# Three stages of a fused Mamba, attention and spectral-filter kernel: order of work at two beginnings, TensorE products of ones, and the direction in which a filter is read

### Which function is being tuned?

```python
# layer 1: Mamba forwards (f) and backwards (b), GroupNorm, SiLU
def _mamba_dir(x, ...):                      # 128 inner channels, 16 states
    xp, z = split(x @ W_in)
    xc = silu(xprev * conv_w[:, 0] + xp * conv_w[:, 1] + conv_b)
    dt_r, Bc, Cc = split(xc @ W_x)
    dt = softplus(dt_r @ W_dt + b_dt)
    h = exp(dt * A) * h + (dt * xc) * Bc     # scan over 1024 positions
    return ((h . Cc) + D * xc) * silu(z) @ W_out
x = silu(groupnorm(y_f + y_b)) + x
# layer 2: causal attention with one head of 64
t = t + softmax(causal(q k^T / 8)) v         # q, k, v from layernorm(t)
# layer 3: 4 experts of 16 spectral filters on lengths 1024, 512, 256, 128
U_plus, U_minus = causal convolutions of layernorm(t) with phi[:, k]
out = sum over experts of weight * (U_plus M_plus + U_minus M_minus + 3 taps)
```

### What does the change do?

At the start, VectorE fills a 128x256 tile with ones and TensorE multiplies it nine times, before it waits for the first tokens. The three small loads for the expert weights are issued ahead of the remaining tokens, and their arithmetic on VectorE and ScalarE is done before the first step size. In the first Mamba unit the gate projection of the next unit moves from state 0 to state 3. In attention, the transposed scores, exponentials and value products of batch 0's first four blocks are placed between its row scores; the last batch's GroupNorm SiLU on ScalarE moves behind them, into slot 0, and the residual on GpSimd behind the weighing of the expert matrices. In the filter stage the Hankel rows are 528 words apart, are read with a step of +1, and the results are written to PSUM with the order reversed.

```diff
+HANKEL_ROW = 528
+WARM = 9
...
+        ones = sb("ones", [128, 256])
...
+                for j, name in enumerate(("log_weights", "gumbel")):
+                    sp.dma_start(e.logits[:, j, :], ...).then_inc(e.logits_in, 16)
+                sp.dma_start(e.sigma[:, :], ...).then_inc(e.logits_in, 16)
                 load_x(1, B, x_in)
...
                             if s == Y_LAG:
                                 if s in turned(not ahead):
                                     turn_drive(u, s, not ahead)
+                                if first and i == 0:
+                                    pe.wait_ge(first_in[1], FIRST[1])
+                                    pe.wait_ge(w_conv_ready, 2)
+                                    scanned(u, WIDE_SHARED[0])
+                                    gate_in(v, j, bv)
...
+                pe.wait_ge(ones_ready, 1)
+                for _ in range(WARM):
+                    nc.tensor.matmul(ps_d[:, 0:256], ones[:, 0:128], ones[:, :], start=True, stop=True)
                 pe.wait_ge(consts, CONSTS)
...
                             if s == 0:
-                                take_z(v, j, first=first and i == 0)
-                                shared_decay_of(u, i, WIDE_SHARED[0], z_taken, v)
                                 if first and i == 0:
+                                    shared_decay_of(u, i, WIDE_SHARED[0], dtx_t_ready, 3)
                                     scale_drive(0, TURNED_STATES[0])
+                                else:
+                                    take_z(v, j)
+                                    shared_decay_of(u, i, WIDE_SHARED[0], z_taken, v)
...
-                            if first and i == 0 and s in (0, 3):
-                                (expert_logits if s == 0 else expert_weights)(nc, dve, e)
...
+                nc.vector.memset(ones[:, :], 1.0).then_inc(ones_ready, 1)
...
+                expert_logits(nc, dve, e)
+                expert_weights(nc, dve, e)
                 dve.wait_ge(exp_ready, 1)
...
@@ attention, TensorE
                 scores(0, 6, 8)
-                normed(1)
+                scores_t(0, 0)
+                scores_t(0, 1)
                 scores(0, 8, 10)
                 maxima(0, 2, rows=2, back=0)
+                normed(1)
+                attend(0, 0)
+                scores_t(0, 2)
                 scores(0, 10, 12)
+                attend(0, 1)
+                scores_t(0, 3)
                 queries(1)
-                scores_t(0, 0)
-                scores_t(0, 1)
+                maxima(0, 3, rows=3, back=0)
+                attend(0, 2)
+                scores_t(0, 4)
                 keys(1)
-                maxima(0, 3, rows=3, back=0)
-                for b in range(B):
+                attend(0, 3)
+                scores_t(0, 5)
+                values(1)
+                slot(0, begun=4)
+                for b in range(1, B):
                     slot(b)
...
@@ attention, ScalarE
+                        if b == 0 and n == 6:
+                            norm_silu(nc, act, g, B - 1)
+                            nc.scalar.preload_act_table_set("natural_log_exp_and_others")
...
@@ filters, TensorE
-                    row = H + 2
+                    row = HANKEL_ROW
...
-                            out = ps_conv[source][:, half, :, 2 * HEAD - n:]
+                            out = ps_conv[source][:, half, :, 2 * HEAD - n:][:, :, ::-1]
...
-                                rows = bass.AP(hankel, dp * row + H - 1 + first - lo,
-                                               [[4 * row, 128], [2 * row + shift, 2], [-1, n]])
+                                rows = bass.AP(hankel, dp * row + H + first - lo - n,
+                                               [[4 * row, 128], [2 * row + shift, 2], [1, n]])
```

More of the change, by code:

```diff
@@ L189, in norm_silu @@
                          bias=g.gn[:, 5:6]).then_inc(g.act_ready, 1)
-TOKEN_NORM = 4
+TOKEN_NORM = 5
 def mamba_stage(nc, ins, a, g, e, x1):
@@ L262, in mamba_stage @@
             dt_psum_ready abs_ready exp_ready ln_ready relu_ready dt_ready dtx_ready dtx_kept gated_ready
-            out_ready a_log_ready one_plus_ready minus_one_ready dt_summed share_ready share_decay skip_ready minus_ready z_kept sum_step
-            dtx_turned dtx_t_ready drive_t_ready drive_turned tok_psum tok_ready ln_step ln_sq ln_rstd xn_ready
+            out_ready a_log_ready one_plus_ready minus_one_ready dt_summed share_ready share_decay skip_ready minus_ready z_kept sum_step ones_ready
+            dtx_turned dtx_t_ready drive_t_ready drive_turned tok_psum tok_ready ln_step ln_rstd xn_ready
             xnt_psum xnt_ready q_psum q_high_ready q_ready k_psum k_high_ready k_ready v_psum v_ready"""
@@ L269, in mamba_stage @@
          dt_psum_ready, abs_ready, exp_ready, ln_ready, relu_ready, dt_ready, dtx_ready, dtx_kept,
-         gated_ready, out_ready, a_log_ready, one_plus_ready, minus_one_ready, dt_summed, share_ready, share_decay, skip_ready, minus_ready, z_kept, sum_step,
+         gated_ready, out_ready, a_log_ready, one_plus_ready, minus_one_ready, dt_summed, share_ready, share_decay, skip_ready, minus_ready, z_kept, sum_step, ones_ready,
          dtx_turned, dtx_t_ready, drive_t_ready, drive_turned,
-         tok_psum, tok_ready, ln_step, ln_sq,
+         tok_psum, tok_ready, ln_step,
          ln_rstd, xn_ready, xnt_psum, xnt_ready, q_psum, q_high_ready, q_ready, k_psum, k_high_ready,
@@ L358, in _ @@
                 sp.dma_start(g.cols[:, :], ins["gn_cols"]).then_inc(weights_in, 16)
+                for j, name in enumerate(("log_weights", "gumbel")):
+                    sp.dma_start(e.logits[:, j, :], bass.AP(ins[name].tensor, 0, [[0, 128], [1, EXPERTS]])
+                                 ).then_inc(e.logits_in, 16)
+                sp.dma_start(e.sigma[:, :], bass.AP(ins["sigma"].tensor, 0, [[0, 128], [1, FILTERS]])
+                             ).then_inc(e.logits_in, 16)
                 load_x(1, B, x_in)
@@ L365, in _ @@
                 sp.dma_start(a.wv[:, :], ins["Wv"]).then_inc(a.weights_in, 16)
[L366 to L370, removed]
                 def store_rows(u, i):
@@ L623, in batch @@
                             if ahead:
[L624 to L628, removed]
+                                if s == 0 and not (first and i == 0):
+                                    if first:
                                         pe.wait_ge(x_in, X_LOADS)
@@ L822, in square @@
                     act.wait_ge(ln_step, 2)
-                    nc.scalar.activation(sq, cen, ACT.Square).then_inc(ln_sq, 1)
+                    nc.scalar.activation(sq, cen, ACT.Square).then_inc(ln_step, 1)
                 def norm_x():
@@ L892, in batch @@
                                     act.wait_ge(z_kept, 1)
-                                    nc.scalar.activation(gate[0][:, :], gate[0][:, :], ACT.Silu).then_inc(gate_ready, 1)
                                 if first or i == 1:
                                     skip_in(u, i)
+                                if first and i == 0:
+                                    scale_drive(u, 7)
+                                    take_z(v, j, first=True)
+                                    nc.scalar.activation(gate[0][:, :], gate[0][:, :], ACT.Silu).then_inc(gate_ready, 1)
                                 silu_gate(v, j)
@@ L906, in batch @@
                                 shared_decay_of(u, i, WIDE_SHARED[1], xc_ready, v + 1)
[L907 to L910, removed]
                             if s == 5:
-                                scale_drive(u, 7)
+                                if not (first and i == 0):
+                                    scale_drive(u, 7)
                                 decay_of(u, i, 7)
@@ L928, in batch @@
                                 take_dt(v, j)
+                                if first and i == 0:
+                                    act.wait_ge(consts, CONSTS)
+                                    nc.scalar.activation(a.ident_r[:, :], ident[:, :], ACT.Copy).then_inc(a.idents, 1)
+                                    nc.scalar.activation(a.ident_bf[:, :], ident[:, :], ACT.Copy).then_inc(a.idents, 1)
                             if s == 14:
@@ L942, in _ @@
                 nc.scalar.preload_act_table_set("natural_log_exp_and_others")
+                act.wait_ge(e.w_step, 2)
+                nc.scalar.activation(e.w[:, 2, :], e.w[:, 0, :], ACT.Exp,
+                                     bias=e.w[:, 1, 0:1]).then_inc(e.softmax_ready, 1)
                 take_low(0, 0)
@@ L1032, in spread_x @@
                 def spread_x():
-                    dve.wait_ge(ln_sq, 1)
+                    dve.wait_ge(ln_step, 3)
                     nc.vector.tensor_reduce(a.small[:, 1, :], sq, AX.X, ALU.add).then_inc(ln_step, 1)
-                    dve.wait_ge(ln_step, 3)
+                    dve.wait_ge(ln_step, 4)
                     nc.vector.tensor_scalar(a.small[:, 1, :], a.small[:, 1, :], 1.0 / C, LN_EPS,
@@ L1203, in _ @@
```

(39 more changed lines are left out.)

### What did one profiled run look like?

The page is one execution under the profiler, slowest core; times in us unless marked ns, Lnnn a source line. Parts: engine busy times, 40 slices in busy tenths (PEclk is TensorE's granted clock), DMA queues, the critical chain, the costliest instruction groups (busy, mean ns, idle before and its releaser), DMA issues. The chain is left out here.

```text
span 932.8 us, 10940 instructions
## 1 busy us (share of the span) xinstructions
PE 834.6 (89%) x3234; PEld 509.9 (55%) x3234; DVE 684.4 (73%) x742; ACT 589.0 (63%) x937; POOL 538.5 (58%) x368
## 2 busy tenths in 40 slices
PE   4399898979998898975987999989999999999997
PEld 1244343434443443433334555557888888888886
DVE  1799899998999899998945555646566665565665
ACT  4677779877795788876515446556555554555554
POOL 4568888889998798896846954312222211212220
PEclk9689899999999899997987999999999999999999
DMA  7759788688859788694709700002243443242432
GB/s 173 278 184 317 272 273 316 260 312 293 298 199 365 253 282 306 234 354 168 267 0 152 147 1 1 1 1 84 97 135 101 125 126 100 91 132 93 135 103 78
DMA packets 72470, 165.67 MB, mean 178 GB/s; under 512 B 24194, under 2 KB 25236, under 8 KB 72420
## 3 DMA queue, kind: packets, MB, share of 16 engines
q1 hardware_dynamic: 72436, 165.27, 54.6%
HBM read 162.99 MB, written 2.26 MB: 177 GB/s over the span
## 5 line engine op out<-in xcount | busy, mean ns | idle before, releaser
L476 POOL TENSOR_TENSOR prod<-hidden,c_wide 128x1024 f32<-128x1024 f32 x128 | 300.5, 2359 | 62.1 <-DVE hidden L1017 53.2
L588 PE MATMUL ps_y<-prod,ident 128*128 128x512 f32 x512 | 246.9, 624 | 29.8 <-ACT ps_y L728 19.3
L1017 DVE TENSOR_TENSOR_SCAN hidden<-decay,ps_d 128x1024 f32<-128x1024 f32 x97 | 221.4, 2283 | 13.4 <-ACT decay L807 5.5
L2053 PE MATMUL ps_conv<-hankel,u_high 128*128 128x512 f32 (+1 forms) x768 | 215.3, 361 | 0.0
L588 PEld LDWEIGHTS ps_y<-prod,ident 128*128 128x128 f32 x512 | 96.5, 197 | 152.6 <-issue 121.4
L2053 PEld LDWEIGHTS ps_conv<-hankel,u_high 128*128 128x128 f32 x768 | 138.6, 189 | 25.5 <-DVE u_t L1916 0.2
L2053 PE MATMUL ps_conv<-hankel,u_low 128*128 128x512 f32 (+1 forms) x384 | 138.1, 360 | 0.0
L2170 DVE TENSOR_TENSOR stack<-ps_conv,stack 64x512 fp32r<-64x512 f32 x128 | 88.2, 689 | 62.1 <-ACT stack L2137 59.6
L1881 POOL CAST block_mix<-even 128x256 fp32r (+1 forms) x32 | 12.7, 396 | 208.7 <-PE sums L1922 208.7
L2170 DVE TENSOR_TENSOR qk<-ps_conv,qk 64x512 fp32r<-64x512 f32 x128 | 88.2, 689 | 50.2 <-ACT qk L2137 47.5
L2137 ACT ACTIVATE stack<-ps_conv 64x512 fp32r<-64x512 f32 x128 | 76.0, 594 | 74.3 <-PE ps_conv L2053 72.4
(11 more groups left out here) (285 smaller groups left out, 1197.9 us busy)
## 6 DMA issues: line engine op xcount, KB each, us to landing
c_wide<-bc_rows SPq DMA_DIRECT2D x128, 512.0 KB, 4.7
b_wide<-bc_rows SPq DMA_DIRECT2D x104, 512.0 KB, 5.5
hankel<-filters SPq DMA_DIRECT2D x32, 1026.0 KB, 5.3
plus<-in_M_phi_plus SPq DMA_DIRECT2D x2, 1024.0 KB, 12.7
minus<-in_M_phi_minus SPq DMA_DIRECT2D x2, 1024.0 KB, 17.5
x_pair<-in_x SPq DMA_DIRECT2D x2, 768.0 KB, 8.5
bc_rows<-mixed_and_low SPq DMA_DIRECT2D x8, 128.0 KB, 4.0
out<-plus SPq DMA_DIRECT2D x8, 128.0 KB, 3.6
```

The source lines that it names most:

```text
L476: nc.gpsimd.tensor_tensor(prod[k % PAIR][:, :], hidden[k % DEEP][:, :], c_wide[s % BC_DEEP][:, :], ALU.mult).then_inc(prod_ready, 1)
L588: mm = nc.tensor.matmul(out, ident[:, :], halves(prod[k % PAIR])[h], start=False, stop=True, skip_group_check=True)
L1017: nc.vector.tensor_tensor_scan(hidden[k % DEEP][:, order], left[:, order], right[:, order], 0.0, ALU.mult, ALU.add).then_inc(hidden_ready, 1)
L2053: mm = nc.tensor.matmul(out, pairs[q][wp][:, 2 * delta + source, :], rows, start=(delta == 0 and term == 0), stop=(delta == 2 * half + 1 a ...
```

### How fast was the old version?

| | before |
|---|---|
| median of 3 runs | 938.0 us |
| the profiled execution's own time / its span | 934.62 / 932.8 us |
| TensorE busy (share) | 834.6 us (89%) |
| VectorE busy | 684.4 us (73%) |
| ScalarE busy | 589.0 us (63%) |
| GpSimd busy | 538.5 us (58%) |
| convolution matmuls, from, to | 631.9 to 924.9 us |
| mean granted TensorE clock 0 to 27, 27 to 60, 484 to 515, 640 to 932 us | 0.89, 0.67, 0.72, 1.00 |

### Did it help?

The edit saved 1.2% of the run time.

The changed kernel takes 928.46 us (median of 4 runs, 925.59 to 929.73) against 939.34 us before (4 runs, one more than the 938.0 us of the table). The ratio is 0.988 with a 95% interval of 0.9836 to 0.9924: it is faster, by 11 us. A second comparison, on another chip, gave 922.74 against 931.78 us, ratio 0.9904 (0.9887 to 0.9922), or 8.9 us. The forecast was 917 us with a range of 903 to 931.

The account below looks back on a forecast made before the run. The prediction put all three places on the path that sets the end, with TensorE never idle in the filters. Terms -1.8 - 4 + 1 - 5 - 10 made about -20, 918 us; it forecast 917, 8 times in 10 between 903 and 931.

Parts of the forecast that it names:

- Arithmetic and gate projection moved out of the first unit: First Mamba unit, scan of state 2 to product of state 4: moving both off the path saves 4 of 8.2 us.
- at most 1 back: First Mamba unit: 1 us is given back because the expert weights may now hold up the first step size.
- Products of ones: Start: they lift TensorE's clock to the upper level, so the first projection of 3.72 us takes about half, -1.8 us.
- Beginning of attention: Batch 0: four blocks fill the 13.8 us gap before the first exponential; less the moved Silu's cost, -5 us.
- Filters: Convolutions: forward reads save 0.040 ns a column, -20 us if order or alignment is the cause; half counted, -10.
- The half that was held back for a reversed write: Filters: writing results backwards may cost the same again, so only -10 of -20 us is counted.
- The other side, 951 us from a dear PSUM write: Filters: backward PSUM writes add a tenth to 229 us of convolution, +23 against -10; slower at all had chance 0.07.

### Why was the prediction right in direction and too large?

The main cause of the measured gain is the first Mamba unit: with the new start alone the kernel is 6.9 us faster (interval 4.7 to 9.1), and from its first scan to that of the second unit the first unit takes 55.3 to 55.4 us in nine traces with the new start, and 64.6 to 65.1 us in five with the old. Most of it is arithmetic on the expert weights that left the path of the scans (9.0 us earlier by the trace, of which 5.8 us are three operations on 128x4 numbers that VectorE had been held on, at 2.1 us each, beside GpSimd). The filters add 3.4 us (0.8 to 6.1), and the new beginning of attention takes 2.5 us (0.7 to 4.4) back. The whole is 939.34 to 928.46 us. The time lay in the range of 903 to 931 us, but the gain was forecast at about 20 us and is half of that. One term has the wrong sign, one was too large and one too small, and that the errors partly cancel, about 7 us too much for attention and 7 for the filters against 2 too little for the start, is luck.

**Arithmetic and gate projection moved out of the first unit: forecast 4 us less, at most 1 back.** Right in mechanism and too small. The wait behind the gate projection and the expert weights' arithmetic left the scans, and the product of state 4 came 11.6 us earlier (50.28 to 38.73 us). The forecast took half of the 8.2 us that lie between the scan of state 2 and this product, and counted the wait of 3.06 us among them. That wait stands ahead of that stretch, and so does the first piece of the arithmetic (2.15 us); in the stretch 6.9 us are arithmetic and 1.3 us a wait for an exponential. So 11.6 us could move and not 8.2, and what the ScalarE chain ahead of the scan of state 6 took back was a wait of 3.30 us and not 4.2: the scan came 8.2 us earlier (57.53 to 49.37), and the next unit's first scan 9.3. No run moves the arithmetic or the projection alone. The moved arithmetic did not hold up the first step size: it waited 2.8 us for a power that GpSimd takes of sigma, and was still done 0.23 us before ScalarE's exponential, which the step size needs as well.

**Products of ones: forecast 1.8 us less.** The projection did fall from 3.72 to 1.95 us, its matmuls starting 0.43 us apart and not 0.85, as at TensorE's upper clock. Nothing of it shows in the first scan, which stands at 26.3 us before and after: the store of the B and C rows was issued at 13.19 us instead of 15.52, but the first load of them, which waits for the store, at 21.06 instead of 19.62. With the change but without the ones both first projections ran at the lower pace (3.75 and 3.35 us for 1.95 and 1.93), the first scan came 1.7 us later, at 27.96, and the kernel took 922.18 against 932.15 us before, a gain of 9.5 us. The ones thus save 1.7 us at the start, and no difference of the whole kernel is shown. What the forecast left out is a cost of the change itself: with three small loads put ahead of them, the remaining token loads are issued at 7.44 and 8.15 us (5.86 and 6.56 before), and the store lands only when the loads ahead of it have. In nine traces with this order the load behind the store is issued at 20.97 to 21.12 us, for stores issued anywhere from 13.01 to 17.21 us; in five with the old order at 19.39 to 19.81. This costs about 1.5 us. The order of the loads wasn't changed alone.

**Beginning of attention: forecast 5 us less; it costs 2.5.** The step that failed is "I count -5": the gap ahead of the first exponential was taken for time on the path. The exponential did move, from 22.2 to 10.5 us behind the first row scores, but what the stage follows is batch 2's LayerNorm: from its scaling to the first convolution it is 102.8 us before and 102.9 after. The scaling came 3.5 us later (47.7 for 44.2 us). Three things stand ahead of it in the traces: keys and values of batch 1 at the lower clock (3.78 and 3.67 us for 2.06 and 2.00), which began behind a wait of 1.90 us for a row maximum; a SiLU with two table loads (3.8 us) on ScalarE, between an exponential and the scaling; and GpSimd's reciprocal root behind the weighing of the expert matrices. To move the SiLU alone left attention at 149.9 us, where the changed kernel beside it took 149.6; to move the root alone left it at 151.7. With SiLU and row maximum moved it was 148.3, and with products put into TensorE's waits besides 148.4, for in both GpSimd's root was still late. With SiLU, row maximum and root all moved it was 144.1, and the scaling 40.2 us behind the first row scores. So the root counts once SiLU and row maximum are out of the way; whether all three have to be moved, and what the lower clock alone is worth, stays open. The full kernel with the three moves took 922.2 against 932.57 us, no better a ratio than the change itself, so this is shown for the stage of one execution and not as a faster kernel.

**Filters: forecast 10 us less, half of 20; they give 3.4.** The step that failed is the pace of the mixing matmuls, 0.427 ns a column, against which the convolution's 0.467 was held. It was read from the weight loads, and these run one matmul ahead: the stretch of ten loads began with the last convolution of 256 columns and lacked the last mixing matmul of 512. The matmuls themselves, in the trace of before:

```profile
741.71 0.28 PE L2053 MATMUL ps_conv<-hankel,u_high 128*128 128x256 f32 x1
741.83 2.02 PE L1922 MATMUL sums<-stack,block_mix 128*128 128x256 f32 x10
743.70 0.40 PE L2053 MATMUL ps_conv<-hankel,u_high 128*128 128x512 f32 x1
```

The ten begin at 741.83 us and the convolution behind them at 743.70: 1.87 us for 4096 columns, 0.457 ns. So there were 0.010 ns a column to gain, times 15360 columns times 32 filters 5 us, and not 20. Of this the stage gave 3.7 us, from 292.7 to 289.0. Rows 528 words apart with the old read alone gave 2.0 of it (290.6 us). The half that was held back for a reversed write wasn't needed: with a forward write, which leaves the right order of the results out, the stage takes 288.96 us, as with the reversed one.

**The other side, 951 us from a dear PSUM write,** didn't come: the two writes differ by less than the 0.03 us by which the stage differs from trace to trace.

### What carries over to other kernels?

A gap ahead of an operation that waits isn't time on the path: look for the chain whose distance to the end stays the same in both traces, and price a reordering by what it does to that chain. Where several engines hold one chain, to free one alone may show nothing, so a cause isn't refuted by a single undo. A tiny operation can cost far more than its size, as those of 2.1 us did here: look at its duration beside what other engines run. The store here came back only with the loads ahead of it in its queue, so what was put ahead of them was paid for at the store. Read the pace of matmuls from the matmuls, counted from the start of a group to the start of the next, and not from weight loads, each of which starts with the matmul ahead of its own.

### What did the runs show of the hardware?

Writing a convolution to PSUM in reversed order costs nothing against rising order (288.96 and 288.96 us from the first to the last of 1152 matmuls), and a read of float32r with step -1 costs 1.7 us in 289, its other first word included. Rows of the moving operand 528 words apart, and not 514, save 2.0 us. The Trainium skill (SBUF — State Buffer, Door 1: The DMA port swizzle) says that SBUF has lines of 16 bytes and that each access that goes on to a new line costs something; 528 words are a multiple of that and 514 are not, so the direction agrees, and no run here shows that this is the reason. The same section says that non-contiguous access patterns in PSUM slow matmuls significantly; reversed runs of neighbours did not here.

Three operations of VectorE on 128x4 numbers took 2.08 to 2.17 us beside a GpSimd operation of 2.35 us and ended with it; after the change, with no GpSimd operation running when they began, they took 0.16, 0.23 and 0.23 us. In all five traces with the old start the second and third take over 2 us.

A store of 128 KB stood in the queue of SyncE behind two loads of 768 KB, one of 256 KB and five of 16 KB. It landed 7.9 us after its issue at 13.19 us in the changed kernel and 3.8 us after its issue at 17.21 us in the one without products of ones, at 21.05 us both times; the last load ahead of it lands at 20.9 us in both.

The filter stage repeats to 0.03 us from trace to trace, while Mamba units behind the first took from 51.4 to 56.4 us in different traces, with the same code. What makes them differ stays open. Differences of a few us in the time of the kernel can hide a gain of 1 or 2 us in a stage.
